# A graph-attention kernel: the order of SyncE's loads in the first head, one tile's take, and ScalarE's first loads

**Profiler page.** One profiled execution on the slowest core, in us unless ns is written; L12 is line 12 of the kernel. 1 busy time (PEld: TensorE's weight loads), 2 busy tenths in 40 slices (PEclk: granted clock), 3 DMA queues, 4 the chain that ended last, 5 costly groups with the idle time before them and its releaser, 6 DMA issues.

```text
span 2301.9 us, 87048 instructions
## 1 busy us (share of the span) xinstructions
PE 2271.8 (99%) x37357; PEld 2183.1 (95%) x37357; DVE 2202.0 (96%) x2110; ACT 1864.3 (81%) x1839; POOL 1631.4 (71%) x1001
## 2 busy tenths in 40 slices
PE   8999999999999999999999999999999999999997
PEld 3548999999999999999999999999999999999997
DVE  6789999999999999999999999999999999999998
ACT  3337899987899897899897899987899987877775
POOL 7667899987767667766666676766676767666664
PEclk9999999999999999999999999999999999999999
DMA  8975654551444341444341444341444441211100
GB/s 296 318 240 189 212 171 160 181 169 56 174 155 146 126 162 43 155 165 146 128 159 52 147 164 146 129 156 64 146 146 148 145 133 69 110 46 65 37 37 37
DMA packets 94592, 318.22 MB, mean 138 GB/s; under 512 B 9792, under 2 KB 21184, under 8 KB 88384
## 3 DMA queue, kind: packets, MB, share of 16 engines
q1 hardware_dynamic: 88480, 295.60, 37.9%
q10 hardware_dynamic: 6048, 22.02, 2.7%
HBM read 281.02 MB, written 36.57 MB: 138 GB/s over the span
## 4 chain that ended last, share of the span: by engine, by line
PE 85%; DVE 8%; issue 2%; DMA 2%; ACT 1%; POOL 1%; SPq 0%; DVEq 0%; ACTq 0%; POOLq 0%
PE acc L1215 40%; PE acc L1217 40%; DVE word L861 6%; PE s_ps L1138 5%; DVE moments L871 1%; DMA raw<-adj_t_dram 1%; PE acc L1150 0%; ACT word L569 0%; DMA att_row<-att_dram 0%; POOL word L981 0%; DMA late_dram<-part_late 0%; DMA x_t<-x_t_dram 0%; PE s_ps L1180 0%; ACT res L603 0%; ACT word L571 0%
## 5 line engine op out<-in xcount | busy, mean ns | idle before, releaser
L1215 PE MATMUL acc<-vals,word 128*128 x18432 | 2097.1, 220 | 8.2 <-POOL word L981 5.5
L1217 PE MATMUL acc<-vals,word 128*128 x18432 | 2097.0, 220 | 0.0
L1215 PEld LDWEIGHTS acc<-vals,word 128*128 128x128 bf16 x18432 | 1801.6, 98 | 9.7 <-issue 9.6
L1217 PEld LDWEIGHTS acc<-vals,word 128*128 128x128 f16 x18432 | 1806.2, 98 | 0.2 <-issue 0.2
L861 DVE SCALAR_TENSOR_TENSOR word<-s_ps,r_word,mask_bytes_even 128x1024 f32<-128x1024 f32 x848 | 1020.4, 1273 | 24.0 <-PE acc L1217 22.6
L861 DVE SCALAR_TENSOR_TENSOR word<-s_ps,r_word,mask_bytes_odd 128x1024 f32<-128x1024 f32 x840 | 1011.4, 1272 | 21.1 <-PE acc L1217 19.0
L569 ACT ACTIVATE word<-s_sb,neg_r_word 128x1024 f32<-128x1024 f32 x576 | 659.8, 1146 | 195.8 <-PE acc L1217 194.4
L981 POOL TENSOR_TENSOR word<-word,mask_bytes_odd 128x1024 f32<-128x1024 f32 x288 | 581.4, 2020 | 294.5 <-ACT word L571 290.0
L981 POOL TENSOR_TENSOR word<-word,mask_bytes_even 128x1024 f32<-128x1024 f32 x288 | 581.3, 2021 | 231.9 <-ACT word L571 226.7
L571 ACT ACTIVATE word<-word,r_word 128x1024 f32<-128x1024 f32 x576 | 663.1, 1151 | 18.8
L560 ACT ACTIVATE mask_bytes_odd<-raw,step 128x1024 uint8<-128x1024 int32 (+1 forms) x144 | 163.4, 1134 | 5.8 <-DMA raw<-adj_t_dram 5.8
(11 more groups left out here) (102 smaller groups left out, 637.1 us busy)
## 6 DMA issues: line engine op xcount, KB each, us to landing
raw<-adj_t_dram SPq DMA_DIRECT2D x246, 512.0 KB, 3.7
vals<-values_dram SPq DMA_DIRECT2D x40, 1560.0 KB, 6.4
s_sb<-s_rows_dram SPq DMA_DIRECT2D x47, 512.0 KB, 3.6
raw<-adj_t_dram ACTq DMA_DIRECT2D x42, 512.0 KB
x_t<-x_t_dram SPq DMA_DIRECT2D x60, 256.0 KB, 4.8
values_dram<-vals SPq DMA_DIRECT2D x8, 1560.0 KB, 6.1
res<-x_dram SPq DMA_DIRECT2D x6, 2048.0 KB, 9.6
h_piece<-h_dram SPq DMA_DIRECT2D x28, 384.0 KB, 4.3
```

Source lines behind the costliest of these rows:

```text
L1215: nc.tensor.matmul(out, hi[:, i * P:(i + 1) * P], v, start=first and place == 0, stop=False, skip_group_check=True)
L1217: last = nc.tensor.matmul(out, lo[:, i * P:(i + 1) * P], v, start=False, stop=True, skip_group_check=True)
```

**Starting point.**

- median of 3 runs: 2306.79 us
- profiled execution: 2303.75 us, span 2301.9 us
- PE busy: 2271.8 us (99%)
- DVE busy: 2202.0 us (96%)
- ACT busy: 1864.3 us (81%)
- POOL busy: 1631.4 us (71%)
- PE waited for the first W tiles: 5.6 us
- PE waited for words of POOL: 5.5 us, 3 times, longest 3.3 us
- ACT waited for raw tiles at L538: 101.6 us, 44 times, longest 4.4 us

**Reference program.**

```
h = (x @ W.T + b).reshape(N, H, DH).transpose(1, 0, 2)      # N 6144, H 8, DH 64, x 6144 x 512
a = einsum('hnd,hdk->hnk', h, aw)
scores = leaky_relu(a[:, :, 0][:, :, None] + a[:, :, 1][:, None, :], 0.2)
mask = (adj > 0)[None, :, :]
p = softmax(where(mask, scores, -1e9), axis=2); p = where(mask, p, 0)
out = einsum('hij,hjd->hid', p, h).transpose(1, 0, 2).reshape(N, H * DH)
return layernorm(x + out)
```

**Change tried.** In the first frame SyncE issues raw tiles 44 and 45 ahead of the store of the bound, and tile 46 behind that store; then it waits for the h stores, loads h piece 2 and raw tile 47, waits for the stored bound and loads its row, loads piece 3, and stores the first head's values last. Before, the order was bound, 44, 45, bound row, values, piece 2, 46, 47, piece 3. Other heads keep their order. VectorE takes wide tile 41 between the halves and the rest of the r words, where it was behind their negated copy. ScalarE issues its first two raw loads only when the last piece of W has landed.

```
--- before.py
+++ after.py
@@ -406,32 +406,33 @@
                                 sp.wait_ge(vals_stored[k], 16 * HEADS // 2)
                         sp.wait_ge(vals_loaded, (f + 1) * 16)
                         load_values(0 if h == HEADS - 1 else h + 1, 1 - h_odd)
-                if splits:
-
-                    if not follows:
-                        sp.wait_ge(late_maxed, 1)
-                        sp.dma_start(t["late"], part_late[:, :]).then_inc(late_stored, 16)
-                    for j in range(FRONT_MASKS + RAW, FRONT_MASKS + 2 * RAW if not follows else 0):
+                if splits and not follows:
+
+                    for j in range(FRONT_MASKS + RAW, FRONT_MASKS + 2 * RAW):
                         load_raw0(j)
-                    for k in range(RAW, 2 * RAW if masks else 0):
+                    sp.wait_ge(late_maxed, 1)
+                    sp.dma_start(t["late"], part_late[:, :]).then_inc(late_stored, 16)
+                    load_raw0(FRONT_MASKS + 2 * RAW)
+                    for k in range(2):
+                        sp.wait_ge(h_stored[k], 16 * (TILES // STORE_T // 2))
+                    sp.wait_ge(h_late_stored, 16)
+                    load_pieces(f, h, 2)
+                    load_raw0(FRONT_MASKS + 2 * RAW + 1)
+                    sp.wait_ge(late_stored, 16)
+                    sp.dma_start(late_row[:, :], t["late"].rearrange("p one -> one p").broadcast_to([P, P])
+                                 ).then_inc(late_loaded, 16)
+                    load_pieces(f, h, 3)
+                    store_values(0, 0)
+                    sp.wait_ge(mask0_set, TILES)
+                elif splits:
+
+                    for k in range(RAW, 2 * RAW):
                         load_raw(c, h, k)
-                    if not follows:
-                        sp.wait_ge(late_stored, 16)
-                        sp.dma_start(late_row[:, :], t["late"].rearrange("p one -> one p").broadcast_to([P, P])
-                                     ).then_inc(late_loaded, 16)
-                        store_values(0, 0)
-                    if not follows:
-                        for k in range(2):
-                            sp.wait_ge(h_stored[k], 16 * (TILES // STORE_T // 2))
-                        sp.wait_ge(h_late_stored, 16)
                     load_pieces(f, h, 2)
-                    for j in range(FRONT_MASKS + 2 * RAW, TILES if not follows else 0):
-                        load_raw0(j)
                     for k in range(2 * RAW, masks):
                         load_raw(c, h, k)
                     load_pieces(f, h, 3)
-                    if not follows:
-                        sp.wait_ge(mask0_set, TILES)
+                if splits:
                     for k in range(RAW if after else 0):
                         load_raw(c, h + 1, k)
                     if splits_next(c, h + 1):
@@ -683,6 +684,7 @@
                                          scale=rstd[:, k:k + 1]).then_inc(bank_normed[1], 1)
 
             act.wait_ge(step_set, 1)
+            act.wait_ge(w_loaded[KB - 1], 16)
             for i in range(RAW):
                 load_raw0(i)
             for i in range(FRONT_MASKS):
@@ -782,6 +784,8 @@
                 for place in (lead[:, a, :], out):
                     nc.vector.tensor_scalar(place.bitcast(dt.int32), arg[:, a, :].bitcast(dt.int32), HALF, None,
                                             ALU.bitwise_and).then_inc(halves_set, 1)
+                if a == 1:
+                    take_wide(FULL + 5)
                 dve.wait_ge(halves_set, a * 4 + 3)
                 nc.vector.tensor_tensor(expo[:, a, :], arg[:, a, :], lead[:, a, :], ALU.subtract).then_inc(halves_set, 1)
                 dve.wait_ge(halves_set, a * 4 + 4)
@@ -831,7 +835,6 @@
                 make_packed(1, r_word[:, :], 3)
                 dve.wait_ge(words_set, 2)
                 nc.vector.tensor_scalar(neg_r_word[:, :], r_word[:, :], -1.0, None, ALU.mult).then_inc(words_set, 1)
-                take_wide(FULL + 5)
                 dve.wait_ge(words_set, 3)
 
             def end_of_front(made):
```

**Outcome.** The kernel needs nearly the same time, 0.4% less.

The changed kernel took 2295.43 us (median of 6 runs, 2294.70 to 2297.78), the kernel before 2306.03 us in the same series (6 runs, 2303.49 to 2307.01). The ratio is 0.996 with a 95% interval of 0.9949 to 0.997: faster by 9.2 us, between 6.9 and 11.8. The time lies under the predicted range of 2297.5 to 2305.5 us.

The account below looks back on a forecast made before the run. From the first frame on TensorE, 99% busy, was taken to set the end. First frame 4.5 plus start 1.5 gave 6.0 us off 2306.8, so 2300.8 us, 8 times in 10 between 2297.5 and 2305.5.

Parts of the forecast that it names:

- The first frame's term: First frame: with tile 46 landing before ScalarE wants it, 4.5 us of some 5.9 us lost by TensorE come back.
- GpSimd's own chain of words and pieces: First frame: said to have little room, so 4.5 us was taken of the some 5.9 us lost.
- The start's term: TensorE's first 14 instructions and the attention row: without a megabyte of raw tiles beside W both land earlier, 1.5 us.
- What the masks had in hand: Front: masks run some 5 us later, held by the 9.45 us that ScalarE idles at the front's end.
- The wide tile: Front: earlier take frees TensorE's 2.52 us wait, but VectorE's work stays the same; 0 to 0.3 us, counted as none.
- The feared way: First frame: VectorE stands for the later bound's row over 3.33 us, TensorE starves, about 2309 us; slower by over 0.2%: 0.07.

**Why the prediction was wrong.**

**The main cause.** The kernel became 9.2 us faster, in the larger part by SyncE's new order in the first head, most of it because the 1560 KB store of the first head's values no longer stands ahead of raw tile 46 and of h piece 2 in SyncE's queue; the smaller part is that ScalarE's first raw loads no longer run beside W. With SyncE's old order put back alone the kernel took 2302.49 us, some 5.8 us more by the ratios; with ScalarE's first loads at once again 2299.60, some 3.0 more (intervals that overlap with the changed kernel's). By the two traces the first frame gave 6.8 us and the front 3.3, and the second frame took 1.9 back. In the kernel before, ScalarE waited 4.42 us for tile 44 and 3.33 us for tile 46, GpSimd's word for TensorE came late, and TensorE stood 3.3 us and then ran at a granted clock of 0.50 (1.2 GHz) for 5 us. In the changed kernel these two waits are 2.04 and 0.88 us, and TensorE runs through. Its first frame fell from 48.97 to 42.16 us. With SyncE's old order put back alone it took 47.33 us; with the values last but the bound first, 44.00. So 3.3 of these 5.2 us go with the values and 1.8 with the bound behind tiles 44 and 45; the last 1.6 us of the 6.81 go with the clock. The bound's place brings its part only once tile 46 no longer stands behind the values and behind SyncE's wait for the stored bound: with only tiles 44 and 45 put ahead of the bound the frame took 50.54 us, as tile 46 then went out 5.3 us after its buffer was free and ScalarE waited 8.59 us for it.

**The first frame's term was too small.** The prediction named this wait and this chain, but priced it at 4.5 us; the traces give 6.81. It counted 5.9 us from the stretch 210 to 220 us and left out what TensorE lost on both sides of it (82 instructions instead of 92 in 205 to 210 us, 89 in 220 to 225). It then took 1.4 us off because GpSimd's own chain of words and pieces was said to have little room. That step was wrong: with the tile in time GpSimd began the word in question at 203.89 us instead of 212.05 and kept its pace of 3.9 us a word, and TensorE never waited for it in that frame. In all four profiles with the new order and the values last the frame is 42.16 or 42.17 us.

**The start's term was too small.** The prediction gave 1.5 us for two raw tiles of 512 KB fewer beside W. The attention row landed at 11.84 instead of 15.39 us, and TensorE, which had stood 1.13 us for W after its first instructions, ran without a break from 4.22 us. Its weight loads reached their steady spacing of 0.43 us at 9.14 instead of 12.09 us (before that it was 0.86 where no wait shows), so of the stretch until 16.1 us that the prediction called paced by W the last 4 us were already at full pace. Both things that set the start moved by about 3 us, and it came through: the wide tiles began 3.0 us earlier in the two profiles, 2.3 us on average over eight with the loads behind W against two without. With ScalarE's first loads at once again the attention row landed at 15.95 us and the kernel took 2299.60 us. The Trainium skill, "DMA: Bandwidth & Descriptors", section "Queues, rings and completion order", says that each DMA engine takes turns between the queues that have work; loads in ScalarE's queue then take turns with W in SyncE's, and the 3.55 us of the attention row agree. In the eight profiles with the loads behind W it landed between 11.84 and 12.92 us, in the two without at 15.39 and 15.95.

**What the masks had in hand was rightly read, and nearly all used.** The prediction let the masks run some 5 us later against 9.45 us of idle time ahead of the exponentials; the last of them began 5.88 us later, the exponentials were wanted 3.00 us earlier, and 0.56 us was left. In this trace the front has no more of this to give.

**The wide tile was rightly counted as nothing.** VectorE works without a gap from the s words to its first word, 8.64 us before and 8.62 after; with the tile taken late again the kernel took 2295.66 us. TensorE's 2.5 us of waiting there are not on the path. The earlier take did not free them either: TensorE waited 2.17, 0.62 and 0.61 us for takes there in the changed kernel.

**A loss that the prediction lacked.** The second frame grew from 45.63 to 47.50 us. SyncE issues the 2048 KB load of x when the next head's values are ready, which GpSimd paces; with the first frame shorter, that load went out 0.2 us ahead of the frame's end instead of 2.3 us, and the frame's third raw tile waited behind it, 4.10 us instead of 2.27. With the load moved behind that tile the frame took 45.08 us; with it in place the second frame after a first one of 42.16 us varied from 46.25 to 47.50 us over three profiles, 46.25 where the load went out 1.3 us ahead of the first frame's end. The sum of the traces is 3.33 + 6.81 - 1.87 = 8.27 us where the prediction had 6.0. The median moved by 10.6 us; executions of one kernel spread over 3 to 4 us, and the interval of 6.9 to 11.8 us holds both.

**The feared way did not come.** The bound's row was used at 205.86 us, earlier than the 208.86 us before, and VectorE stood for nothing in that frame, though the store of the bound, 0.5 KB, took 11.4 us to complete instead of 9.85. The Trainium skill, "DMA: Bandwidth & Descriptors", section "Anatomy of one DMA — SWDGE (gpsimd) path", gives about 2 us for the fixed cost of a transfer that GpSimd issues, most of it the receipt of the write, and warns of a surprisingly long delay when the target is HBM. This store is issued by SyncE, and with other transfers under way these traces show some five times that; here the measurement decides.

**What stays open.** With the values directly behind the bound and ahead of tile 46, TensorE stopped for 4.67 us in the middle of a tile, at an "issue" that names no engine, with words ready. The trace counts one packet of an instruction queue between 185 and 190 us and the next only after 200 us, where the kernel before and the changed kernel have one in between. That would fit a late load of TensorE's instructions, but the trace does not say whose queue it is, and nothing was tried on it. Also open is how tile 46 would come with the values ahead of it but no wait for the stored bound, without that stop, and why the clock fell after one stand and not after another.

**What to carry to other kernels.**

When one engine's late load stalls another through a ring of buffers, look at what stands ahead of that load in its queue, by size: moving a large store that nobody needs soon behind all small loads was worth 3.3 us here, and moving two loads ahead of a small slow store was worth nothing until that was done. Look as well at what the issuing engine itself waits for ahead of that load: standing for a stored 0.5 KB kept a load back for 5.3 us in one run, while the DMA engines had nothing to do. Count the loss from the last full stretch to the next full stretch, with the clock that follows a stand, and not over the worst stretch alone. After a stall is gone, look one frame on: transfers paced by another engine now arrive closer to the next need.

**What the runs showed of the hardware.**

- A store of 0.5 KB from 128 partitions took 9.85 us to complete before and 11.4 after; around its end the core moved only 57 to 133 GB/s for 6 us before, and 35 to 140 GB/s for 8 us after, with loads waiting behind it. With tiles 44 and 45 ahead of the store and no load behind it, the store was issued at 187.09 us and complete at 196.56, though the DMA engines moved nothing from 193 us on.
- TensorE's granted clock fell to 0.50 after a stand of 3.3 us in the first frame of the kernel before, and stayed at 1.00 in the first frame with SyncE's old order put back, whose stands were 2.7 us and shorter. The length of a stand alone does not tell: ahead of the first word the kernel before stood 2.52 us and then had 0.50 from 169 to 172 us, and the changed kernel with the wide tile taken late again stood the same 2.52 us there and stayed at 1.00.
- The begin of the wide tiles moved by 2.3 us between profiles of the same front (142.26 to 144.54 us); in the changed kernel's own, TensorE stood 0.26 us in all from 16 us to that begin, in the latest of them 1.81 us.
